# First attention: which engine multiplies the second head's probabilities by their reciprocal sums

## The chip, the cores and the metric

One Trainium2 chip, 8 cores, the same program on each with its own two of the 16 batch entries. The metric is the device time in microseconds of the slowest core for one execution; a kernel's figure is the median of its runs.

## The reference, cut to what matters

The computation is one self attention over 2 x 16 heads ("first attention"), then two cross attentions with 16 heads of 128 and an MLP. The change touches the softmax of the first attention:

```python
rq = q + r_w_bias[None, :, :, None]
score = jnp.einsum('bndi,bndj->bnij', rq, k) * SCALE
prob = jax.nn.softmax(score, axis=-1)              # 16 heads, 256 x 256 per batch entry and head
attn_vec = jnp.einsum('bnij,bndj->bndi', prob, v)
attn_out = jnp.einsum('od,bdl->bol', Wo, attn_vec.reshape(bsz, 1024, qlen)) + bo[None, :, None]
```

The kernel takes the softmax as exp(score - max), with the row sums accumulated by the same instruction, then a reciprocal, then a multiplication of the probabilities by it. That multiplication is called the normalisation here.

## The kernel before, in words

Each engine has its own program, written out by hand; they meet at semaphores only. The first attention runs in 16 steps (`UNITS`), step s = 2p + b for pair of heads p (0 to 7) and batch entry b (0, 1). The two heads of a pair are called A (x = 0) and B (x = 1). In step s the engines do this, in this order:

- TensorE: `scores0(s)` (12 matmuls, L968; it waits for the exponentials of step s-1), a projection job, `transposes0(s-1)` (8, L983; it waits for `normA_done`, `normB_done` of step s-1 and for the copies of step s-2 out of the same PSUM banks), `weighted0(s-2)` (8, L998), further projections, and in even steps `out_product0`. After step 15 come a projection and the last `transposes0(15)`.
- VectorE: the copy of A's transposed probabilities of step s-2 out of PSUM (L725, `pt_a`), in even steps `av_low` (L720), the two row maxima (L801), the low parts of q and k (L700, L704), its share of a weight piece's low part (L690), the two reciprocals (L810), the normalisation of A (L814, two instructions of 128 x 256, one for each 128 rows), and in the last steps the value evacuation (L715).
- ScalarE: the same copy for B (L517), the high part of a weight piece (L477), the four exponentials (L569).
- GpSimd: in step s its share of the low part of that step's weight piece (L417, after ScalarE's high part), and then the normalisation of B (L441, one instruction of 128 x 512 with a broadcast second operand), which waits for the reciprocal.

The order on VectorE around the change, in before (L808 to L818):

```python
for x in range(2):
    dve.wait_ge(exp0_done, 2 * s + x + 1)
    dve.reciprocal(rsum[x][:, b, :], sums[x][:, b, :]).then_inc(rec0_done, 1)
dve.wait_ge(rec0_done, 2 * s + 1)
for it in range(2):
    row = probs[0][b][:, it, :]
    ins = dve.tensor_scalar(row, row, rsum[0][:, b, it:it + 1], None, ALU.mult)
ins.then_inc(normA_done, 1)
```

After the 16 steps follow a bridge with the first layer norm (L584 and L824 on), two cross attentions of 20 steps each and the MLP. None of them uses the first attention's normalisation.

Of the kernel before, what the change touches and what calls it, by code (L numbers as in the profile page):

```python
# [23 lines left out]
ALU = mybir.AluOpType  # L24
# [3 lines left out]
P = 128  # L28
CORES = 8
B = 2  # L30
L = 256
# [48 lines left out]
def columns(piece, count=PIECE):  # L80

    return count // 2 if piece in HALVES else count
# [74 lines left out]
def build(nc, d, out):  # L157
    with ExitStack() as ctx:
        def sb(name, shape, dt=F32):
            return ctx.enter_context(nc.sbuf_tensor(name, shape, dt))  # L160
# [18 lines left out]
        probs = [[sb(f"p{x}{i}", [P, 2, L]) for i in range(2)] for x in "AB"]  # L179
        probsT = [[sb(f"pT{x}{i}", [P, 2, L]) for i in range(2)] for x in "AB"]  # L180
        nmax, sums, rsum = ([sb(f"{n}{x}", [P, 2, 2]) for x in "AB"] for n in ("nmax", "sums", "rsum"))
# [68 lines left out]
        def flat(tile):  # L250
            return tile.rearrange("p b l -> p (b l)")
# [10 lines left out]
        def param(ly, which, first=0, count=H):  # L262
            at = SMALL["params"][0] + H * (4 * ly + which) + first
            return small[:, at:at + count]

        def raw_of(piece):
            return raw[NUMBER[piece] % RAW_SLOTS]

        def hi_lo(piece):

            if piece[0] in HELD:
                i = LONG.index(piece) % LONG_SLOTS
                return long_hi[i], long_lo[i]
            i = SHORT.index(piece) % SHORT_SLOTS
            return short_hi[i], short_lo[i]
# [125 lines left out]
        @block.gpsimd  # L401
        def _(pool):
            pool.memset(eps[:], EPS).then_inc(const, 1)
            pool.memset(mean_w[:], 1.0 / P).then_inc(const, 1)
            pool.memset(ones[:], 1.0).then_inc(const, 1)

            def split(piece):

                if LO_DVE == PIECE:
                    return  # L410
                hi, lo = hi_lo(piece)
                cut = slice(columns(piece, LO_DVE), columns(piece))
                if HI_ACT > LO_DVE:
                    pool.wait_ge(split_hi_act, NUMBER[piece] + 1)
                if HI_ACT < PIECE:
                    pool.wait_ge(split_hi_dve, NUMBER[piece] + 1)
                pool.tensor_tensor(lo[:, cut], raw_of(piece)[:, cut], hi[:, cut].bitcast(F32), ALU.subtract).then_inc(split_lo_pool, 1)  # L417

            def add_bias(n):

                pool.wait_ge(out_bias_in, 16 * B * (n + 1))
                pool.wait_ge(xn_ready, B * (n + 1))
                pool.tensor_tensor(flat(X[:]), flat(X[:]), flat(out_bias[:]), ALU.add).then_inc(bias_added, 1)

            def bias_k(ly):

                if ly:
                    pool.wait_ge(s_done, H * ly)
                for b in range(B):
                    pool.tensor_copy(k_sb[:, :, b, P:P + 1], param(ly, BIAS_K).rearrange("p (h o) -> p h o", o=1)).then_inc(bias_k_ready, 1)  # L430

            for piece in SPLIT_AHEAD:
                split(piece)
            for s in range(UNITS):
                p, b = divmod(s, 2)
                for piece in SPLIT_SELF.get(s, []):
                    split(piece)

                pool.wait_ge(rec0_done, 2 * s + 2)
                factor = rsum[1][:, b, :].rearrange("p (i o) -> p i o", o=1).to_broadcast([P, 2, L])  # L440
                pool.tensor_tensor(probs[1][b][:], probs[1][b][:], factor, ALU.mult).then_inc(normB_done, 1)  # L441
                if s == SHIFT_STEP - 2:
                    pool.wait_ge(shift_rows_in, 32)
                    pool.tensor_tensor(shift_diff, shift_rows, shift_off, ALU.subtract).then_inc(shift_ready, 1)
                if s == 4:
                    bias_k(0)
            for piece in SPLIT_BRIDGE:
                split(piece)
            add_bias(0)
            for ly in range(LAYERS):  # L450
                for h in range(STEPS):
                    for piece in SPLIT_CROSS[ly].get(h, []):
                        split(piece)
                if ly == 0:
                    bias_k(1)
                    for piece in SPLIT_BETWEEN:
                        split(piece)
                add_bias(ly + 1)
# [218 lines left out]
        def _(dve):  # L677
# [14 lines left out]
            def evac(job):  # L692

                n, (kind, *at) = JOB[job], job
                bank = bank_of(n)
                if kind in ("q0", "k0"):
                    p = at[0]
                    if kind == "q0":
                        dve.wait_ge(q0_hi_ready, p + 1)
                        dve.scalar_tensor_tensor(flat4(q0_lo[p % 2][:]), bank[:], rwb[:, p:p + 1], flat4(q0_hi[p % 2][:]).bitcast(F32),  # L700
                                                 ALU.add, ALU.subtract).then_inc(q0_ready, 1)
                    else:
                        dve.wait_ge(k0_hi_ready, p + 1)
                        dve.scalar_tensor_tensor(flat4(k0_lo[p % 2][:]), bank[:], 0.125, flat4(k0_hi[p % 2][:]).bitcast(F32),  # L704
                                                 ALU.mult, ALU.subtract).then_inc(k0_lo_ready, 1)
                elif kind == "V":
                    ly, j = at
                    dve.wait_ge(proj_done, n + 1)
                    if ly:

                        dve.wait_ge(av_done, H * (ly - 1) + 2 * j + 2)
                    half, first = j // (H // 4), 256 * (j % (H // 4))
                    dve.wait_ge(shift_in[half], 16 * (ly + 1))
                    by = shift[half][:, first:first + 256].rearrange("p (o v) -> p o v", o=1).to_broadcast([P, B, 256])
                    dve.tensor_tensor(v_sb[:, :, 256 * j:256 * j + 256], bank[:].rearrange("p (b v) -> p b v", b=B), by,  # L715
                                      ALU.add).then_inc(v_ready, 1)

            def av_low(p):
                dve.wait_ge(av0_hi_ready, p + 1)
                dve.tensor_tensor(av_lo[:], AVB[:], av_hi[:].bitcast(F32), ALU.subtract).then_inc(av0_lo_ready, 1)  # L720

            def pt_a(u):
                dve.wait_ge(t0_done, 2 * u + 1)
                wait(dve, av0_done, u - 1)
                dve.tensor_copy(flat(probsT[0][u % 2][:]), TB[0][:]).then_inc(ptA_ready, 1)  # L725
# [67 lines left out]
            for s in range(UNITS):  # L793
                p, b = divmod(s, 2)
                if p >= 1:
                    pt_a(s - 2)
                if b == 0 and p >= 2:
                    av_low(p - 2)
                for x in range(2):
                    dve.wait_ge(s0_done, 2 * s + x + 1)  # L800
                    dve.tensor_reduce(nmax[x][:, b, :], SB[x][:].rearrange("p (i j) -> p i j", i=2), AX_X, ALU.max,  # L801
                                      negate=True).then_inc(max0_done, 1)
                for job in SELF_STEPS[s - 1] if s else []:
                    if job[0] in ("q0", "k0"):
                        evac(job)
                for piece in SPLIT_SELF.get(s, []):
                    split(piece)
                for x in range(2):  # L808
                    dve.wait_ge(exp0_done, 2 * s + x + 1)
                    dve.reciprocal(rsum[x][:, b, :], sums[x][:, b, :]).then_inc(rec0_done, 1)  # L810
                dve.wait_ge(rec0_done, 2 * s + 1)
                for it in range(2):
                    row = probs[0][b][:, it, :]
                    ins = dve.tensor_scalar(row, row, rsum[0][:, b, it:it + 1], None, ALU.mult)  # L814
                ins.then_inc(normA_done, 1)
                for job in SELF_STEPS[s]:
                    if job[0] == "V":
                        evac(job)  # L818
                if s == CONTEXT_STEP:
                    dve.wait_ge(c_hi_ready, 1)  # L820
                    dve.tensor_tensor(c_lo[:], c_raw[:], c_hi[:].bitcast(F32), ALU.subtract).then_inc(c_lo_ready, 1)
# [21 lines left out]
            for i in range(B * KT):  # L843
                ins = dve.tensor_scalar(diag[:, P * i:P * i + P], ident, rstd0[:, i:i + 1], None, ALU.mult)
# [413 lines left out]
```

## Time and profile before

| | before |
|---|---|
| median of 3 runs | 263.75 us (263.26 to 264.31) |
| profiled execution: time | 265.28 us |
| profiled execution: span of its slowest core (core 2) | 263.5 us |
| spans of the eight cores | 260.9 to 263.5 us |
| busy TensorE / VectorE / ScalarE / GpSimd | 250.5 / 197.4 / 189.5 / 97.2 us |
| first attention, steps 0 to 15 | about 19 to 105 us of the span |
| GpSimd, normalisation of B (L441) | 16 instructions, 17.1 us |
| VectorE, normalisation of A (L814) | 32 instructions, 22.1 us |

The profiled execution took 265.28 us, 1.78 us more than its slowest core's span, and 1.53 us more than the median. Spans and starts below are microseconds from the first instruction of core 2. A busy TensorE says little of its pauses, since the ends of matmuls are modelled; its pauses are read from the starts.

### The profile page before, as it was taken

The numbers are of one execution on the slowest core, as the hardware profiler recorded it, in microseconds if no ns is written. First come the engines' busy times: TensorE is split into PE (matmuls) and PEld (weight loads), VectorE is DVE, ScalarE is ACT, GpSimd is POOL, SyncE is SP. The second block draws the span as 40 slices with busy tenths as digits, with TensorE's granted clock in tenths as the row PEclk, the third lists the DMA queues.
The fourth block names the chain that finished last, engine by engine and source line by source line (L and its number), as shares of the span: only waits on it lengthen the run. The fifth ranks groups of instructions, "written<-read, shape, count | busy, mean of one in ns | idle before, by whom it ended". The sixth has DMA issues, their size and how long they took to land.

```text
span 263.5 us, 5724 instructions; the slowest of 8 cores (260.9 to 263.5 us)
## 1 busy us (share of the span) xinstructions
PE 250.5 (95%) x1966; PEld 224.9 (85%) x1966; DVE 197.4 (75%) x449; ACT 189.5 (72%) x493; POOL 97.2 (37%) x82
## 2 busy tenths in 40 slices
PE   6599999999999998999999999999989999999896
PEld 5588977787778676779899999999979999998795
DVE  1459998879788998549667878986846789986632
ACT  4469885878667885656887788955678889965480
POOL 1375454335132553422652223442625254510100
PEclk9688999999999999999999999999899989999999
DMA  6988244742120234162584632544734255800001
GB/s 154 261 211 234 85 133 124 96 94 87 75 74 9 80 104 137 27 215 80 152 243 96 167 144 85 162 162 94 143 123 162 81 180 165 96 2 0 2 1 40
DMA packets 10076, 30.18 MB, mean 115 GB/s; under 512 B 1120, under 2 KB 2880, under 8 KB 10048
## 3 DMA queue, kind: packets, MB, share of 16 engines
q1 hardware_dynamic: 9616, 28.25, 38.6%
q10 hardware_dynamic: 432, 1.57, 2.8%
q8 instruction: 16, 0.26, 0.4%
q14 instruction: 12, 0.10, 0.1%
HBM read 29.54 MB, written 0.28 MB: 113 GB/s over the span
## 4 chain that ended last, share of the span: by engine, by line
PE 67%; DVE 14%; ACT 9%; issue 6%; DMA 3%; SPq 0%; ACTq 0%; DVEq 0%
PE bank L146 16%; PE bank L148 13%; PE bank L147 13%; PE bank L998 5%; PE bank L968 5%; PE bank L983 4%; PE bank L1124 4%; PE bank L1043 4%; PE bank L1034 3%; DMA u_raw<-in_u 3%; DVE pA L814 2%; ACT v_sb L628 2%; ACT pB L569 1%; ACT long_hi L477 1%; DVE v_sb L715 1%
## 5 line engine op out<-in xcount | busy, mean ns | idle before, releaser
L417 POOL TENSOR_TENSOR short_lo<-raw,short_hi 128x576 fp32r<-128x576 f32 (+1 forms) x34 | 48.7, 1435 | 62.5 <-ACT short_hi L477 62.5
L417 POOL TENSOR_TENSOR long_lo<-raw,long_hi 128x576 fp32r<-128x576 f32 x17 | 25.6, 1504 | 42.7 <-ACT long_hi L477 42.6
L477 ACT ACTIVATE short_hi<-raw 128x1024 fp32r<-128x1024 f32 (+1 forms) x34 | 34.2, 1010 | 2.8 <-DMA raw<-in_w_halves 2.8
L628 ACT ACTIVATE v_sb<-bank,c_nmax 128x129 f32<-128x129 f32 x64 | 22.9, 364 | 14.8 <-DVE c_nmax L874 14.3
L690 DVE TENSOR_TENSOR short_lo<-raw,short_hi 128x448 fp32r<-128x448 f32 (+1 forms) x34 | 25.6, 753 | 3.5 <-ACT short_hi L477 3.5
L441 POOL TENSOR_TENSOR pB<-pB,rsumB 128x512 f32<-128x512 f32 x16 | 17.1, 1068 | 29.7 <-DVE rsumB L810 29.7
L569 ACT ACTIVATE pA<-bank,nmaxA 128x256 f32<-128x256 f32 x32 | 14.9, 470 | 12.8 <-DVE nmaxA L801 12.4
L146 PE MATMUL bank<-q0h,long_hi 128*128 128x256 f32 x64 | 20.9, 327 | 1.8 <-DVE v_sb L715 1.4
L814 DVE TENSOR_SCALAR pA<-pA,rsumA 128x256 f32<-128x256 f32 x32 | 22.1, 732 | 0.0
L777 DVE TENSOR_SCALAR v_sb<-v_sb,c_rsum 128x128 f32<-128x128 f32 x64 | 20.5, 361 | 1.1
L504 ACT ACTIVATE k_sb<-bank,small 128x256 f32<-128x256 f32 x32 | 13.4, 474 | 9.9 <-PE bank L148 9.7
L1124 PE MATMUL bank<-k_sb,v_sb 128*128 128x129 f32 x128 | 20.1, 280 | 0.2
L1043 PE MATMUL bank<-v_sb 128*128 128x128 f32 x128 | 19.8, 277 | 0.0
L146 PE MATMUL bank<-c_lo,short_hi 128*128 128x256 f32 x64 | 19.4, 303 | 0.0
L146 PE MATMUL bank<-long_lo,av_hi 128*128 128x256 f32 x64 | 18.6, 291 | 0.2 <-DVE av_lo L765 0.2
L146 PE MATMUL bank<-short_lo,c_hi 128*128 128x256 f32 x64 | 18.7, 292 | 0.0
L871 DVE COPY v_sb<-bank 128x256 f32<-128x256 f32 x32 | 13.5, 423 | 6.5 <-PE bank L1034 6.4
L622 ACT ACTIVATE av_hi<-bank,small 128x256 fp32r<-128x256 f32 x32 | 15.2, 475 | 4.3 <-PE bank L1043 4.3
L147 PE MATMUL bank<-c_hi,short_lo 128*128 128x256 f32 x64 | 18.2, 285 | 0.0
L147 PE MATMUL bank<-q0h,long_lo 128*128 128x256 f32 x64 | 18.2, 285 | 0.0
L148 PE MATMUL bank<-q0h,long_hi 128*128 128x256 f32 x64 | 18.2, 285 | 0.0
L765 DVE SCALAR_TENSOR_TENSOR av_lo<-bank,small,av_hi 128x256 fp32r<-128x256 f32 x32 | 15.3, 478 | 3.9 <-ACT av_hi L622 3.6
(162 smaller groups left out, 888.1 us busy)
## 6 DMA issues: line engine op xcount, KB each, us to landing
raw<-in_w SPq DMA_DIRECT2D x47, 512.0 KB, 3.9
raw<-in_w_halves SPq DMA_DIRECT2D x4, 256.0 KB, 5.6
v_sb<-shift_dram ACTq DMA_DIRECT2D x2, 512.0 KB, 6.2
u_raw<-in_out_biases SPq DMA_DIRECT2D x6, 128.0 KB, 8.7
shift<-shift_dram SPq DMA_DIRECT2D x1, 512.0 KB, 7.7
shift<-shift_dram ACTq DMA_DIRECT2D x1, 512.0 KB, 6.7
X<-in_x SPq DMA_DIRECT2D x1, 256.0 KB, 2.8
u_raw<-in_u SPq DMA_DIRECT2D x1, 256.0 KB, 6.7
```

The lines of the kernel that those rows point to most:

```text
L146: pe.matmul(out, w_hi, m_lo, start=start, stop=False, skip_group_check=skip)
L147: pe.matmul(out, w_lo, m_hi, start=False, stop=False, skip_group_check=skip)
L148: return pe.matmul(out, w_hi, m_hi, start=False, stop=stop, skip_group_check=skip)
L417: pool.tensor_tensor(lo[:, cut], raw_of(piece)[:, cut], hi[:, cut].bitcast(F32), ALU.subtract).then_inc(split_lo_pool, 1)
L477: act.activation(hi[:, cut], raw_of(piece)[:, cut], ACT.Copy).then_inc(split_hi_act, 1)
L569: ins = act.activation(probs[x][b][:, it, :], SB[x][:, L * it:L * it + L], ACT.Exp, bias=nmax[x][:, b, it:it + 1], accum_out=sums[x][:, b, ...
L628: ins = act.activation(cp[u % 3][:, b, :], SB[u % 2][:, 256 * b:256 * b + P + 1], ACT.Exp, bias=c_nmax[:, u % 3, b:b + 1], accum_out=c_sum ...
L690: dve.tensor_tensor(lo[:, cut], raw_of(piece)[:, cut], hi[:, cut].bitcast(F32), ALU.subtract).then_inc(split_lo_dve, 1)
L777: ins = dve.tensor_scalar(row, row, c_rsum[:, i, b:b + 1], None, ALU.mult)
L814: ins = dve.tensor_scalar(row, row, rsum[0][:, b, it:it + 1], None, ALU.mult)
L1043: ins = pe.matmul(weighted(u)[:, P * b:P * b + P], v_sb[:, b, P * (h - 3):P * (h - 3) + P], cpT[u % 2][:, b, :], start=True, stop=True)
L1124: ins = pe.matmul(SB[u % 2][:, 256 * b:256 * b + P + 1], q_sb[u % 2][:, b, :], k_sb[:, h - 1, b, :], start=True, stop=True)
```

## The change

GpSimd's normalisation of B (L441, with its wait for the reciprocals) goes. VectorE does it instead, behind that of A, in the form that A has: two instructions of 128 x 256 with one scalar for each row. `normB_done` is now raised by VectorE. VectorE's program is 32 instructions longer, GpSimd's 16 shorter; TensorE, ScalarE and the DMA queue keep their order, and only line numbers move. GpSimd no longer waits for anything of the softmax, so its weight pieces follow each other with ScalarE's high parts alone ahead of them.

```diff
@@ -436,9 +436,6 @@
                 for piece in SPLIT_SELF.get(s, []):
                     split(piece)
 
-                pool.wait_ge(rec0_done, 2 * s + 2)
-                factor = rsum[1][:, b, :].rearrange("p (i o) -> p i o", o=1).to_broadcast([P, 2, L])
-                pool.tensor_tensor(probs[1][b][:], probs[1][b][:], factor, ALU.mult).then_inc(normB_done, 1)
                 if s == SHIFT_STEP - 2:
@@ -808,11 +805,12 @@
                 for x in range(2):
                     dve.wait_ge(exp0_done, 2 * s + x + 1)
                     dve.reciprocal(rsum[x][:, b, :], sums[x][:, b, :]).then_inc(rec0_done, 1)
-                dve.wait_ge(rec0_done, 2 * s + 1)
-                for it in range(2):
-                    row = probs[0][b][:, it, :]
-                    ins = dve.tensor_scalar(row, row, rsum[0][:, b, it:it + 1], None, ALU.mult)
-                ins.then_inc(normA_done, 1)
+                for x in range(2):
+                    dve.wait_ge(rec0_done, 2 * s + x + 1)
+                    for it in range(2):
+                        row = probs[x][b][:, it, :]
+                        ins = dve.tensor_scalar(row, row, rsum[x][:, b, it:it + 1], None, ALU.mult)
+                    ins.then_inc((normA_done, normB_done)[x], 1)
```

The place on VectorE, step 14 of the first attention, in before (nmax are the negated row maxima, pA the probabilities of head A, pTA their transposed copy):

```order
L801 TENSOR_REDUCE nmaxA<-bank 128x2
L801 TENSOR_REDUCE nmaxB<-bank 128x2
L690 TENSOR_TENSOR short_lo<-raw,short_hi 128x448
L810 RECIPROCAL rsumA<-sumsA 128x2
L810 RECIPROCAL rsumB<-sumsB 128x2
L814 TENSOR_SCALAR pA<-pA,rsumA 128x256 x2
L715 TENSOR_TENSOR v_sb<-bank,shift 128x2x256
L725 COPY pTA<-bank 128x512
```

The same step on VectorE with the change:

```order
L798 TENSOR_REDUCE nmaxA<-bank 128x2
L798 TENSOR_REDUCE nmaxB<-bank 128x2
L687 TENSOR_TENSOR short_lo<-raw,short_hi 128x448
L807 RECIPROCAL rsumA<-sumsA 128x2
L807 RECIPROCAL rsumB<-sumsB 128x2
L812 TENSOR_SCALAR pA<-pA,rsumA 128x256 x2
L812 TENSOR_SCALAR pB<-pB,rsumB 128x256 x2
L712 TENSOR_TENSOR v_sb<-bank,shift 128x2x256
L722 COPY pTA<-bank 128x512
```

Two instructions on pB stand behind the two on pA, ahead of the value evacuation and of the copy pTA; nothing else moved.

The place on GpSimd, steps 1 to 4 (short_lo and long_lo are low parts of weight pieces; minus is before, plus the change):

```order
 L417 TENSOR_TENSOR long_lo<-raw,long_hi 128x576
-L441 TENSOR_TENSOR pB<-pB,rsumB 128x512
 L417 TENSOR_TENSOR short_lo<-raw,short_hi 128x576
-L441 TENSOR_TENSOR pB<-pB,rsumB 128x512
-L444 TENSOR_TENSOR v_sb<-v_sb 32x128
-L417 TENSOR_TENSOR short_lo<-raw,short_hi 128x576
-L441 TENSOR_TENSOR pB<-pB,rsumB 128x512
-L417 TENSOR_TENSOR short_lo<-raw,short_hi 128x576
-L441 TENSOR_TENSOR pB<-pB,rsumB 128x512
+L441 TENSOR_TENSOR v_sb<-v_sb 32x128
+L417 TENSOR_TENSOR short_lo<-raw,short_hi 128x576 x2
 L430 COPY k_sb<-small 128x16 x2
```

Of GpSimd's program only the instructions on pB are gone (L441 of the change is L444 of before).

## Rows read from the trace of the kernel before

**Rows 1.** The cores: span, mean granted TensorE clock

```profile
core 2: 263.5 us, clock 0.966
...
core 6: 260.9 us, clock 0.987
```

**Rows 2.** Busy time by stage: us, then PE, PEld, DVE, ACT, POOL busy (count), clock

```profile
30.00:85.00 55.00, 55.00 (x450) 43.66 (x449) 47.73 (x94) 42.62 (x120) 21.44 (x20) 1.00 0.33 83
85.00:105.00 20.00, 18.84 (x156) 14.45 (x155) 18.32 (x37) 15.52 (x46) 9.93 (x8) 1.00 0.32 106
```

**Rows 3.** The chain that ended last, step 7's and step 8's scores: start, us, what

```profile
55.64 0.91 PE bank L968 x12
...
60.07 0.91 PE bank L968 x12
```

**Rows 4.** Timeline of TensorE: start, us, then what; in brackets idle time and releaser

```profile
32.99 0.38 PE L998 MATMUL bank<-pTB,v_sb 128*64 128x256 f32 x1
33.30 0.39 PE L968 MATMUL bank<-k0l,q0h 64*128 64x256 f32 x2
...
91.86 0.38 PE L998 MATMUL bank<-pTB,v_sb 128*64 128x256 f32 x1
92.35 0.39 PE L968 MATMUL bank<-k0l,q0h 64*128 64x256 f32 x2
...
99.95 0.28 PE L148 MATMUL bank<-c_hi,short_hi 128*128 128x256 f32 x1
100.30 0.63 PE L983 MATMUL bank<-small,pA 128*128 128x128 f32 x4
...
103.70 0.28 PE L148 MATMUL bank<-short_hi,c_hi 128*128 128x256 f32 x1
104.95 0.63 PE L983 MATMUL bank<-small,pA 128*128 128x128 f32 x4 [0.97 <-DVE pTA L725]
```

**Rows 5.** Timeline of VectorE, steps 11 to 15

```profile
79.03 0.69 DVE L801 TENSOR_REDUCE nmaxA<-bank 128x2 f32<-128x512 f32 x1 [0.56 <-PE bank L968]
...
81.80 1.38 DVE L814 TENSOR_SCALAR pA<-pA,rsumA 128x256 f32<-128x256 f32 x2
...
84.91 0.67 DVE L801 TENSOR_REDUCE nmaxA<-bank 128x2 f32<-128x512 f32 x1
...
97.50 0.17 DVE L810 RECIPROCAL rsumB<-sumsB 128x2 f32<-128x2 f32 x1 [0.60 <-ACT pB L569]
97.58 1.38 DVE L814 TENSOR_SCALAR pA<-pA,rsumA 128x256 f32<-128x256 f32 x2
...
100.08 0.67 DVE L801 TENSOR_REDUCE nmaxA<-bank 128x2 f32<-128x512 f32 x1
...
102.83 1.38 DVE L814 TENSOR_SCALAR pA<-pA,rsumA 128x256 f32<-128x256 f32 x2
104.13 0.68 DVE L725 COPY pTA<-bank 128x512 f32<-128x512 f32 x1
```

**Rows 6.** Timeline of GpSimd, step 14's normalisation and step 15's weight piece

```profile
97.74 1.07 POOL L441 TENSOR_TENSOR pB<-pB,rsumB 128x512 f32<-128x512 f32 x1 [1.40 <-DVE rsumB L810]
98.98 1.43 POOL L417 TENSOR_TENSOR short_lo<-raw,short_hi 128x576 fp32r<-128x576 f32 x1 [0.17 <-ACT short_hi L477]
```

**Rows 7.** The instructions of line 814: durations min/median/max in ns, first and last start

```profile
L814 DVE TENSOR_SCALAR pA<-pA,rsumA x32: 331/732/1133, 22.9 to 103.1; 128x256 f32<-128x256 f32 x32
```

**Rows 8.** The chain that ended last, second normalisation instruction of step 14

```profile
97.83 1.13 DVE pA L814
```

**Rows 9.** Timeline of VectorE in the bridge: other runs of such instructions, GpSimd idle

```profile
116.64 0.88 DVE L844 TENSOR_SCALAR pB<-small,rstd 128x128 f32<-128x128 f32 x4
...
121.40 0.73 DVE L742 TENSOR_SCALAR pTA<-X,mv,rstd 128x256 f32<-128x256 f32 x2
```

**Rows 10.** The instructions of lines 844 and 742: durations min/median/max in ns

```profile
L844 DVE TENSOR_SCALAR pB<-small,rstd x4: 280/281/288, 116.6 to 117.2; 128x128 f32<-128x128 f32 x4
...
L742 DVE TENSOR_SCALAR pTA<-X,mv,rstd x6: 405/410/412, 121.4 to 246.6; 128x256 f32<-128x256 f32 x6
```

## The prediction, made before the changed kernel ran

> **What bounds the kernel now.** I read the cores first. The slowest, core 2, has a span of 263.5 us [rows 1]; the changed stage, the first attention, ends near 105 us of it. So the question is what its 16 steps wait for, and what of that the multiplication of B's probabilities holds up.
>
> In the busy times of 30 to 85 us TensorE is busy throughout, VectorE has 7.3 us of 55 idle and GpSimd is idle for more than half of it [rows 2]. A full TensorE row can hide pauses, so I looked at starts. In the chain of waits step 7's scores begin at 55.64 and step 8's at 60.07 us [rows 3], 4.43 us apart, and the chain between them stays on TensorE. The other odd steps from 3 to 11 without a value projection take 4.42 or 4.43 us too: TensorE's own work sets the pace up to step 12. A multiplication that ends sooner or later by some tenths changes nothing there. VectorE in step 11 still waits 0.56 us for scores [rows 5].
>
> In steps 12 to 15 this turns. TensorE's starts show small pauses. Its last value matmul and the next scores are 0.31 us apart where it is never held (32.99 to 33.30), but 0.49 before step 14's scores: 0.18 lost. A projection matmul takes 0.12 us of pace, yet the transposes at 100.30 follow the last such start by 0.35: 0.23 lost. The last transposes, at 104.95, follow 103.70 by 1.25: 1.13 lost, and they wait for the copy pTA on VectorE [rows 4]. Together TensorE has **1.54 us** of pauses there; all eight cores show the last one with 0.97 to 0.99 us of idle time.
>
> What holds it is one loop through two engines. From the normalisation of step 11 (81.80) to the maxima of step 12 (84.91), and so on to the copy at 104.13, VectorE works without a pause except where its second reciprocal waits for ScalarE's exponentials, which in turn wait for VectorE's maxima [rows 5]. So each delay on VectorE between a reciprocal and the next step's maxima is passed on. The normalisation of A lies exactly there.
>
> **Why that row is so long.** Two instructions of 128 x 256 take 1.38 us together, and the next instruction starts 1.30 after the first (102.83 to 104.13) [rows 5]. But the shortest of the 32 takes 331 ns and the longest 1133 [rows 7]. The chain has step 14's second one from 97.83, 0.25 us behind the first (97.58), for 1.13 us [rows 5, 8]. GpSimd's multiplication of B runs from 97.74 to 98.81 [rows 6]. The first of the pair starts ahead of GpSimd and is short; the second starts after it and ends 0.15 us behind it. The two engines hold each other up: VectorE's own work is some 0.5 us, and 0.8 are spent waiting for GpSimd's access to the memory.
>
> **The change part by part.**
> - *Removed: GpSimd's 16 multiplications*, 1.07 us each [rows 6]. By themselves worth nothing: GpSimd has idle time in every step. Their worth is that VectorE's second instruction is no longer held.
> - *Added: two instructions of 128 x 256 on VectorE a step*, with four in a row now. Their pace is not in this trace for four of that size, so I bound it. From below: four of 128 x 128 take 0.88 us with the last lasting 0.28, so they start 0.20 apart [rows 9, 10]. From above: two of 128 x 256 with two scalars each take 0.73 with 0.41 for the last, so 0.32 apart [rows 9, 10]. I take 0.25, the distance seen between two of this very instruction while nothing held the first. Four then occupy VectorE for 4 x 0.25 = 1.00 us until the next can start, against 1.30 now: **0.30 us less in each step**, with ends at 0.8 (0.50 less) and 1.28 (0.02 less).
> - *The added wait* on the second reciprocal costs nothing: it was issued before the first multiplication and takes 0.17 us [rows 5]. Nothing queues behind it that did not already wait for the pair.
> - *When the results come.* A is ready about 0.6 us after the start instead of 1.38, B about 1.1 instead of some 1.23 (GpSimd began 0.16 behind VectorE and took 1.07). Both of TensorE's conditions come earlier, none later.
> - *GpSimd's weight pieces* no longer queue behind a multiplication. In step 15 the piece starts 0.17 us after GpSimd fell idle, because ScalarE's high part was only just ready [rows 6]; it starts when ScalarE allows, as before. No weight transfer is released sooner by it than ScalarE releases it.
>
> **The sum.** Up to step 10 the saving falls into VectorE's idle time: nothing. Step 11's normalisation is the first whose end is passed on; with steps 12 to 15 that makes five: 5 x 0.30 = 1.50 us off the last copy pTA at 104.13. TensorE could start the last transposes at most 1.54 us earlier, so this just fits; it is the next to be late if VectorE gained more. I take **1.4 us**, a little under 1.50, since each of the five has to be handed through ScalarE and back without loss. Everything after 105 us hangs on those transposes on all engines and moves with them; ScalarE waited for no weight transfer there, so no transfer sets a new limit. The profiled execution's own time is 265.28 us for a span of 263.5, 1.53 above the median of 263.75. The sum would put that execution at 263.9 and its span at 262.1; against the median it is 263.75 - 1.4 = **262.35 us**.
>
> **A rule that would give more.** The row shows 0.25 us between two multiplications of 128 x 256 and 0.20 for 128 x 128 [rows 5, 8 to 10]. The Trainium skill, VectorE: DVE Perf Modes, section "The TRN2 errata — SBUF-src ops pay a fixed extra latency per instruction", gives an op from memory to memory 58 cycles plus the elements divided by the mode's factor at 0.96 GHz. With factor 2 that is an estimate of 0.19 us for 256 elements, 0.78 for four and 0.52 saved a step; five steps would give 2.6, cut to TensorE's 1.54: 262.2 us. For 128 elements it would say 0.13 where the trace has 0.20, so the measurement decides, and the sum above goes by the trace.
>
> **Rivals.**
> 1. *The pace is the upper bound.* Four in a row at 0.32 us take 1.28: nothing gained, 263.7 us. For it: no row has four of this size. Against it: the L742 instructions last 0.41 us each, these 0.33 when not held [rows 7, 10], so they are of another kind. Chance 0.09.
> 2. *Gained and given back in TensorE's clock.* Core 6 has 0.021 more of mean clock than core 2 and is 2.6 us shorter [rows 1]: 0.01 of the clock is worth some 1.2 us. If fewer pauses bring the clock down by 0.005 to 0.01 in the later stages, or one of the five handovers does not pass its saving on, 0.3 to 0.9 us are left: around 263.1 us. For it: the clock differs between dies for the same program. Against it: TensorE's work is the same, and 1.4 us in 263 is little. Chance 0.24.
> 3. *Slower: VectorE becomes the bound.* If the long second instruction were this operation's true pace in a row (the pair's 0.65 us for each), four would take 2.60 instead of 1.30. It decides as soon as the pace is above 0.325. Steps 11 to 15 would add 5 x 1.30 = 6.5 us, and the eleven before them 14.3 against 7.3 idle in 30 to 85 us, up to 7 more: 270 to 277 us. For it: the median of 732 ns. Against it: the shortest is 331, and the long ones end with GpSimd's. Chance 0.04.
> 4. *A weight piece holds the longer run.* A run of four on VectorE could meet GpSimd's share of a weight piece, 1.43 us long. In step 14 the run would last from 97.58 to 98.6, the piece begins at 98.98 [rows 5, 6]: 0.4 us apart, and ScalarE's high part, which releases it, moves with the exponentials. One meeting in the last steps would cost up to 1.4 us and cancel the gain: 263.75 us. The Trainium skill, SBUF — State Buffer, section "Who interferes with whom", has such VectorE operations and GpSimd take a shared pair of ports for a whole instruction, the later one blocked; by that rule, with which the 1133 ns row agrees, every added multiplication is one more that can be blocked. Chance 0.04.
>
> **How the numbers follow.** My forecast has 0.59; 262.35 us is its time, with its own range of 261.8 to 262.9 from paces of 0.20 (cut by TensorE's pauses) to 0.27 and the scatter of medians. Half a per cent, 1.32 us, is about what a measurement of this kernel can tell from no change; the line is at 262.43, close to the forecast. So of the forecast's 0.59 some 0.43 falls below it, and rival 2's small end adds 0.04: faster 0.47. The rest of the forecast, rivals 1, 2 and 4 give 0.47 for within 0.5%. Slower: rival 3 and 0.02 of unknown, 0.06. The range takes in the forecast, rivals 1, 2 and 4 with the scatter of 0.5 us seen between runs: 261.3 to 263.9.
>
> **What would show it.** Right: VectorE's four multiplications start 0.25 us apart, none near 1.1 us, and take 1.05 to 1.1 in all; the idle time ahead of the last transposes falls from 0.97 to below 0.3 us; they start near 103.5 on core 2 if its early steps run alike; steps up to 11 keep 4.43 us. Wrong: a pace above 0.3 (rival 1), a pace of 0.65 with VectorE's idle time gone (rival 3), a multiplication that ends with a GpSimd weight piece (rival 4), or a stage from 105 us to the end that is longer by more than 0.5 us at a lower clock (rival 2).

## The result and the profile after

The changed kernel takes 262.62 us (median of 9 runs, 261.73 to 262.82), before 263.75 (9 runs): 1.1 us less. The ratio of the runs is 0.9953, 95% interval 0.9940 to 0.9965, so 0.47% less. Executions in which one die ran at a lower clock are left out of all ratios and medians here and below. The profiled execution took 261.73 us, with spans of 258.5 to 259.9.

The cores of the profiled execution (span, mean granted TensorE clock):

```profile
core 0: 259.9 us, clock 0.980
core 1: 258.5 us, clock 1.000
```

Its best cores are at full clock, which none was in the profile before [rows 1]. The difference of the two slowest spans, 3.6 us, is therefore only in part the change's. I compare instead the **stage**: from the first scores matmul of step 0 to the out-product matmul behind the last transposes, on cores whose clock is full in it. Before it is 86.86 to 86.89 us (cores 4 to 7), with the change 85.52 to 85.57 (all eight): **1.32 us less**. The first and the last matmul of the stage, before (core 6) and with the change (core 0):

```profile
18.59 0.39 PE L968 MATMUL bank<-k0l,q0h 64*128 64x256 f32 x2
105.45 0.50 PE L146 MATMUL bank<-av_lo,long_hi 128*128 128x512 f32 x1
...
17.92 0.38 PE L966 MATMUL bank<-k0l,q0h 64*128 64x256 f32 x2
103.49 0.50 PE L146 MATMUL bank<-av_lo,long_hi 128*128 128x512 f32 x1
```

From there to the end, the cores at full clock need 155.4 to 155.5 us with the change; before, core 6 needed 155.5. This remainder is a coarser measure than the stage: in later profiles single cores at full clock needed 154.6 us for it. So nothing is seen to be given back behind the stage, to within some tenths of a us.

VectorE's timeline of the changed kernel, steps 14 and 15 (start, us, what, in brackets idle time and releaser):

```profile
93.03 1.08 DVE L687 TENSOR_TENSOR short_lo<-raw,short_hi 128x448 fp32r<-128x448 f32 x1
...
94.52 0.17 DVE L807 RECIPROCAL rsumB<-sumsB 128x2 f32<-128x2 f32 x1 [0.33 <-ACT pB L566]
94.61 0.60 DVE L812 TENSOR_SCALAR pA<-pA,rsumA 128x256 f32<-128x256 f32 x2
95.12 0.61 DVE L812 TENSOR_SCALAR pB<-pB,rsumB 128x256 f32<-128x256 f32 x2
95.64 0.69 DVE L712 TENSOR_TENSOR v_sb<-bank,shift 128x512 f32<-128x512 f32 x1
...
99.61 0.60 DVE L812 TENSOR_SCALAR pA<-pA,rsumA 128x256 f32<-128x256 f32 x2
100.12 0.61 DVE L812 TENSOR_SCALAR pB<-pB,rsumB 128x256 f32<-128x256 f32 x2
100.65 0.69 DVE L722 COPY pTA<-bank 128x512 f32<-128x512 f32 x1
```

Two multiplications now take 0.60 us where they took 1.38 [rows 5]; four of them free the engine 1.03 to 1.04 us after their start (94.61 to 95.64, 99.61 to 100.65) where two needed 1.30. The durations of all 64 (min/median/max in ns):

```profile
L812 DVE TENSOR_SCALAR pA<-pA,rsumA x32: 332/346/357, 21.7 to 99.9; 128x256 f32<-128x256 f32 x32
L812 DVE TENSOR_SCALAR pB<-pB,rsumB x32: 343/349/353, 22.2 to 100.4; 128x256 f32<-128x256 f32 x32
```

None is near the 1133 ns of before [rows 7]. TensorE's timeline around the places of its three pauses:

```profile
89.65 0.38 PE L996 MATMUL bank<-pTB,v_sb 128*64 128x256 f32 x1
89.96 0.39 PE L966 MATMUL bank<-k0l,q0h 64*128 64x256 f32 x2
...
97.56 0.28 PE L148 MATMUL bank<-c_hi,short_hi 128*128 128x256 f32 x1
97.68 0.60 PE L981 MATMUL bank<-small,pA 128*128 128x128 f32 x4
...
101.06 0.28 PE L148 MATMUL bank<-short_hi,c_hi 128*128 128x256 f32 x1
101.48 0.63 PE L981 MATMUL bank<-small,pA 128*128 128x128 f32 x4
```

The distances are 0.31, 0.12 and 0.42 us, where they were 0.49, 0.35 and 1.25 [rows 4]: two pauses are gone, 0.30 us of the third is left. TensorE still waits there for the copy pTA: the copy ends at 101.34 us (100.65 + 0.69), the transposes start at 101.48. Distances of scores from step 3 to step 13 are those of before within 0.01 us.

The busy times by stage (us, then PE, PEld, DVE, ACT, POOL):

```profile
30.00:85.00 55.00, 55.00 (x448) 43.02 (x447) 45.74 (x115) 42.44 (x122) 11.26 (x10) 1.00 0.35 83
85.00:103.50 18.50, 18.36 (x155) 14.21 (x153) 16.89 (x42) 14.62 (x41) 4.28 (x3) 1.00 0.35 115
```

From 30 to 85 us GpSimd is busy for 11.3 us instead of 21.4, and VectorE, with more instructions, for 45.7 instead of 47.7 [rows 2]. (These are the slowest cores of the two profiles. Step 0 starts at 19.09 us before and at 17.92 with the change, so the windows do not hold quite the same work.)

### The profile page after: what moved, and what is told of

The parts are those of the page before. It is cut to its first block, busy times and chain, and to the rows that moved or that the text cites. A ratio compares the mean times of both kernels' runs of the same rounds, so it can differ in the third digit from the quotient of the medians.

```text
span 259.9 us, 5740 instructions; the slowest of 8 cores (258.5 to 259.9 us)
## 1 busy us (share of the span) xinstructions
PE 248.0 (95%) x1966; PEld 222.7 (86%) x1966; DVE 195.5 (75%) x481; ACT 189.5 (73%) x493; POOL 80.8 (31%) x66
## 4 chain that ended last, share of the span: by engine, by line
PE 61%; DVE 17%; ACT 11%; issue 8%; DMA 2%; SPq 0%; ACTq 0%; DVEq 0%
PE bank L146 15%; PE bank L148 12%; PE bank L147 12%; PE bank L996 4%; PE bank L966 4%; PE bank L981 4%; PE bank L1122 3%; ACT v_sb L625 3%; PE bank L1041 2%; PE bank L1032 2%; DMA u_raw<-in_u 2%; ACT av_hi L619 2%; DVE av_lo L762 2%; ACT pB L566 2%; DVE v_sb L774 1%
## 5 line engine op out<-in xcount | busy, mean ns | idle before, releaser
L687 DVE TENSOR_TENSOR short_lo<-raw,short_hi 128x448 fp32r<-128x448 f32 (+1 forms) x34 | 25.4, 748 | 3.2 <-ACT short_hi L474 3.2
L774 DVE TENSOR_SCALAR v_sb<-v_sb,c_rsum 128x128 f32<-128x128 f32 x64 | 21.4, 376 | 1.1
L147 PE MATMUL bank<-short_hi,c_lo 128*128 128x256 f32 x64 | 18.3, 286 | 0.0
L148 PE MATMUL bank<-short_hi,c_hi 128*128 128x256 f32 x64 | 18.2, 285 | 0.0
L474 ACT ACTIVATE long_hi<-raw 128x1024 fp32r<-128x1024 f32 x17 | 18.0, 1060 | 0.0
```

The source lines that it names most:

```text
L147: pe.matmul(out, w_lo, m_hi, start=False, stop=False, skip_group_check=skip)
L148: return pe.matmul(out, w_hi, m_hi, start=False, stop=stop, skip_group_check=skip)
L474: act.activation(hi[:, cut], raw_of(piece)[:, cut], ACT.Copy).then_inc(split_hi_act, 1)
L687: dve.tensor_tensor(lo[:, cut], raw_of(piece)[:, cut], hi[:, cut].bitcast(F32), ALU.subtract).then_inc(split_lo_dve, 1)
L774: ins = dve.tensor_scalar(row, row, c_rsum[:, i, b:b + 1], None, ALU.mult)
```

## The experiments

Two theories stood against each other. **Loop theory:** the gain is what VectorE saves between a step's reciprocals and the next maxima; it is saved because GpSimd no longer holds its second multiplication, and it counts in steps 11 to 15 only. **GpSimd theory:** the gain is GpSimd's: less to do, B and the weight pieces sooner, in all steps.

In the table, "VectorE freed after" is the time from the start of the first multiplication in one of the last steps to the start of VectorE's next instruction of another kind.

| kernel | VectorE freed after | stage at full clock | ratio to before |
|---|---|---|---|
| before | 1.30 us | 86.87 us | |
| the change | 1.04 | 85.55 | 0.9953 |
| from step 11 on alone | 1.04 | 85.60 | (one run) |
| steps 0 to 10 alone | 1.30 at the end | 86.86 | 1.0007 |
| one multiplication more | 1.30 | 86.92 | 1.0012 |
| GpSimd behind head A | 0.51 | 85.24 | 0.9944, 0.9953 |
| GpSimd half of head B | 1.14 | 86.01 | 0.9973 |
| GpSimd beside, to no use | 1.83 | 92.65 | 1.0179 |
| from step 12 on | 1.04 | 85.86 | (one run) |
| step 15 alone | 1.04 there | 86.64 | (one run) |

### Which steps count

```diff
+                if not (s >= 11):
                     pool.wait_ge(rec0_done, 2 * s + 2)
...
+                if s == 11:
+                    dve.wait_ge(normB_done, 11)
+                for x in range(2 if s >= 11 else 1):
```

This is the change with one condition more. The next three kernels have another condition in its place, `s < 11`, `s >= 12` and `s >= 15`; the wait of step 11 moves to step 12 or 15 with it, and `s < 11` needs none.

> VectorE normalises both heads in steps 11 to 15 alone; GpSimd keeps head B in steps 0 to 10. Measured by the stage: from the first scores matmul of step 0 to the out-product matmul behind the last transposes, on cores whose clock is full there (before 86.87 us, the change 85.55). Loop theory (the gain is the 0.26 us that VectorE saves between a step's second reciprocal and the next maxima, and it counts from step 11 on): the stage is 85.5 to 85.6 us, the whole gain of 1.3, and the time 1.1 to 1.4 us below before. GpSimd theory (the gain is spread over the 16 instructions taken off GpSimd, whose weight pieces and results come sooner in every step): 5/16 of it, a stage of about 86.45 and a time 0.4 us below before.

Measured: stage 85.60 us on both cores at full clock in it, so 1.27 of the 1.32 us come from five steps. The time adds only its direction: one run that counts, 264.37 us, against a median of 266.34 for before on the same chip (16 runs). (The wait in step 11 keeps the two raisers of `normB_done` in order.)

> The opposite part: VectorE normalises both heads in steps 0 to 10, GpSimd head B in steps 11 to 15. Loop theory: in steps 0 to 10 TensorE's own work sets the pace, so the stage stays at 86.8 to 86.9 us, the idle time ahead of the last transposes at 0.9 to 1.0 us, and the time within 0.3 us of before. GpSimd theory: 11/16 of the gain, a stage of about 85.95, a time 0.8 us below before.

Measured: stage 86.86 us on the two cores at full clock, ratio 1.0007 (0.9983 to 1.0030). The pause before the last transposes is the one of before, from TensorE's timeline of core 4:

```profile
103.13 0.63 PE L985 MATMUL bank<-small,pA 128*128 128x128 f32 x4 [0.98 <-DVE pTA L726]
```

Eleven steps without GpSimd's multiplication give nothing, where 11/16 of the gain was to be expected from the GpSimd theory. That rules it out.

> VectorE normalises both heads in steps 12 to 15 only, GpSimd head B in steps 0 to 11: does step 11 count as the fifth? Loop theory as predicted (five steps, 0.26 us each): the stage from the first scores matmul to the out-product matmul behind the last transposes is 0.26 longer than with step 11 (85.55 to 85.60), so 85.8 to 85.9 us at full clock. If step 11's saving falls into VectorE's idle time after all, it is 85.6.

Measured: 85.84 to 85.91 us on all cores of one execution, 0.26 more than with step 11 (85.60). Step 11 counts as the fifth.

> VectorE normalises both heads in step 15 only, GpSimd head B in all others. Loop theory: one of the five parts of the gain, 0.26 us: stage 86.6 us at full clock, 0.7 us idle ahead of the last transposes (before 0.98). If most of the gain came from the last step alone, where TensorE visibly waits, the stage would be near 85.6.

Measured: 86.60 to 86.67 us in one execution, some 0.24 less than before; the pause on the slowest core is

```profile
103.53 0.63 PE L987 MATMUL bank<-small,pA 128*128 128x128 f32 x4 [0.76 <-DVE pTA L726]
```

The last step, where TensorE visibly waits, makes one fifth of the gain; the other four arrive there through the loop.

### Is it VectorE's time

```diff
                     ins.then_inc((normA_done, normB_done)[x], 1)
+                dve.tensor_scalar(v_sb[:, 1, 1536:1792], X[:, 0, :], rsum[1][:, b, 1:2], None, ALU.mult)
```

> The change with one multiplication of 128 x 256 more on VectorE in each step, behind the four, into a place that nobody reads; it waits for nothing. Loop theory: the run takes five times 0.26 us, each step from 11 on is 0.26 longer, the stage is 86.8 to 86.9 us and the time is back within 0.3 us of before. GpSimd theory: GpSimd has no part in it and VectorE has idle time in most steps, so the stage stays at 85.5 to 85.7 and the time at that of the change.

Measured: 86.91 and 86.93 us on the cores at full clock, ratio 1.0012 (0.9984 to 1.0039). VectorE in step 14:

```profile
96.26 0.60 DVE L812 TENSOR_SCALAR pA<-pA,rsumA 128x256 f32<-128x256 f32 x2
96.77 0.61 DVE L812 TENSOR_SCALAR pB<-pB,rsumB 128x256 f32<-128x256 f32 x2
97.30 0.34 DVE L814 TENSOR_SCALAR v_sb<-X,rsumB 128x256 f32<-128x256 f32 x1
97.56 0.68 DVE L712 TENSOR_TENSOR v_sb<-bank,shift 128x512 f32<-128x512 f32 x1
```

One multiplication of 0.26 us a step, on which nobody waits, takes the whole gain back. A and B are ready as early here as in the change (1.12 us after the first start), and GpSimd has as little to do. So neither of these is the gain; it is five times the time for which VectorE is occupied.

### Who held whom

```diff
                 pool.wait_ge(rec0_done, 2 * s + 2)
+                pool.wait_ge(normA_done, s + 1)
```

> The kernel before with one wait more: GpSimd begins head B only when VectorE has ended head A. The two no longer overlap, B is ready about 0.5 us later than before (1.7 us after VectorE's start instead of 1.2). Loop theory with the two engines holding each other up: VectorE's pair takes 0.60 us instead of 1.38 and frees the engine 0.78 us sooner in each step; the stage falls to TensorE's own limit, 85.3 to 85.5 us, as good as the change or 0.1 to 0.2 better, though GpSimd keeps all 16 instructions. GpSimd theory (what counts is when B is ready and what GpSimd has to do): the stage is 86.9 to 87.4, no faster than before, and the time up to 0.5 us above it.

> GpSimd with head B behind VectorE's head A, again, to be compared with the change on one chip. Loop theory: from the scores of step 12 to the out-product matmul 22.93 us as in its first trace, 0.3 below the change, and a time of 1.3 to 1.6 us below before; against the change 0.1 to 0.4 us better, which may be too little to tell by the time alone.

Measured: ratios 0.9944 (0.9911 to 0.9977) and 0.9953 (0.9931 to 0.9975); the second beside the change on one chip. Its stage is 85.22 to 85.25 us on all eight cores of the second profile, 0.31 below the change and 1.63 below before, a little more than the 0.1 to 0.2 that I expected against the change. From the scores of step 12 to the out-product matmul it is 22.92 us in both profiles. VectorE and GpSimd in step 14 of the first profile:

```profile
96.69 0.60 DVE L815 TENSOR_SCALAR pA<-pA,rsumA 128x256 f32<-128x256 f32 x2
97.20 0.69 DVE L716 TENSOR_TENSOR v_sb<-bank,shift 128x512 f32<-128x512 f32 x1
...
97.43 1.04 POOL L442 TENSOR_TENSOR pB<-pB,rsumB 128x512 f32<-128x512 f32 x1 [1.71 <-DVE pA L815]
```

GpSimd has all its 16 multiplications, B is ready 1.78 us after VectorE's start instead of 1.23, and the kernel is as fast as the change. The wait added shows no cost, and the overlap that it removes had cost 0.79 us of VectorE a step (0.51 until the next instruction instead of 1.30). B is ready later than before and the kernel is faster, so within this range the time at which B is ready is not what counts. Here TensorE has no pause left before the last transposes, which start 0.12 us behind the matmul ahead of them, so VectorE's further 0.53 us a step buy only 0.31 in all.

> The changed kernel again, on the chip of the two experiments beside it. All theories: 1.1 to 1.3 us below before, each step from 12 on as in its first trace (from the scores of step 12 to the out-product matmul behind the last transposes 23.25 us, before 24.5).

Measured: ratio 0.9954 (0.9934 to 0.9973), stage 85.51 to 85.56 us. The time alone doesn't tell it from GpSimd behind head A; the stage does.

GpSimd's share halved (VectorE takes A and the second row block of B; TensorE's waits follow):

```diff
-                factor = rsum[1][:, b, :].rearrange("p (i o) -> p i o", o=1).to_broadcast([P, 2, L])
-                pool.tensor_tensor(probs[1][b][:], probs[1][b][:], factor, ALU.mult).then_inc(normB_done, 1)
+                factor = rsum[1][:, b, 0:1].to_broadcast([P, L])
+                pool.tensor_tensor(probs[1][b][:, 0, :], probs[1][b][:, 0, :], factor, ALU.mult).then_inc(normB_done, 1)
...
+                row = probs[1][b][:, 1, :]
+                dve.tensor_scalar(row, row, rsum[1][:, b, 1:2], None, ALU.mult).then_inc(normA_done, 1)
```

> GpSimd multiplies half of head B (128 x 256), VectorE head A and then the other half. Loop theory: VectorE's second instruction is held only as long as GpSimd's shorter one lasts, some 0.5 to 0.6 us; its longest is 0.6 to 0.7 us instead of 1.13; the next instruction follows 1.05 to 1.10 us after the first. The gain is near that of the change: 23.2 to 23.4 us from the scores of step 12 to the out-product matmul. If GpSimd's instruction did not hold VectorE's, and the 1.13 us were the second instruction's own, it would stay at 1.13, the third would come on top, and the distance would be 24.5 or more.

Measured: ratio 0.9973 (0.9955 to 0.9991), stage 85.99 to 86.03 us. The lines of step 14:

```profile
95.80 0.95 DVE L814 TENSOR_SCALAR pA<-pA,rsumA 128x256 f32<-128x256 f32 x2
96.68 0.34 DVE L818 TENSOR_SCALAR pB<-pB,rsumB 128x256 f32<-128x256 f32 x1
96.94 0.68 DVE L715 TENSOR_TENSOR v_sb<-bank,shift 128x512 f32<-128x512 f32 x1
...
95.96 0.65 POOL L441 TENSOR_TENSOR pB<-pB,rsumB 128x256 f32<-128x256 f32 x1 [1.22 <-DVE rsumB L810]
```

and of the whole run:

```profile
L814 DVE TENSOR_SCALAR pA<-pA,rsumA x32: 332/528/707, 22.6 to 101.1; 128x256 f32<-128x256 f32 x32
```

GpSimd's instruction is 0.42 us shorter (0.65 for 1.07), VectorE's longest 0.43 shorter (0.707 for 1.133): between these two cases the held time follows GpSimd's duration one for one. GpSimd's half took more than half, so the engine is free after 1.14 and not 1.05 to 1.10 us. From the scores of step 12 to the out-product matmul it is 23.69 to 23.72 us, outside the 23.2 to 23.4 that I expected: the mechanism held, the size was missed. The gain by the count is 5 x 0.16 = 0.8 us, measured 0.86.

GpSimd busy beside the change, with no data in common:

```diff
+                pool.wait_ge(rec0_done, 2 * s + 2)
+                same = flat(z_hi[:]).bitcast(F32)
+                wait(pool, aside, s)
+                pool.tensor_tensor(v_sb[:, 1, 1024:1536], same, same, ALU.mult).then_inc(aside, 1)
```

> The change, and GpSimd multiplies 128 x 512 of other data into a place that nobody reads, released where head B's multiplication was. Nobody waits for it. Loop theory with the two engines holding each other up: VectorE's second of four instructions is again 1.13 us long, the run of four frees the engine 1.8 us after its start (1.04 in the change, 1.30 before), each step from 11 on is 0.78 longer than in the change: 27 us or so from the scores of step 12 to the out-product matmul, a time 2 to 4 us above before. If only data dependencies counted, it would be the time of the change.

Measured: ratio 1.0179 (1.0147 to 1.0210), some 4.7 us above before, from two runs. The stage is 92.6 to 92.7 us on all eight cores. VectorE's and then GpSimd's lines, first of step 15, then of step 14:

```profile
107.11 1.38 DVE L817 TENSOR_SCALAR pA<-pA,rsumA 128x256 f32<-128x256 f32 x2
108.41 0.60 DVE L817 TENSOR_SCALAR pB<-pB,rsumB 128x256 f32<-128x256 f32 x2
108.94 0.67 DVE L727 COPY pTA<-bank 128x512 f32<-128x512 f32 x1
...
107.27 1.07 POOL L443 TENSOR_TENSOR v_sb<-z_hi 128x512 f32<-128x512 f32 x1 [4.19 <-DVE rsumB L812]
...
101.47 1.77 DVE L817 TENSOR_SCALAR pB<-pB,rsumB 128x256 f32<-128x256 f32 x2
103.15 0.68 DVE L717 TENSOR_TENSOR v_sb<-bank,shift 128x512 f32<-128x512 f32 x1
...
101.56 1.52 POOL L418 TENSOR_TENSOR short_lo<-raw,short_hi 128x576 fp32r<-128x576 f32 x1 [0.17 <-ACT short_hi L479]
```

The two instructions share no data. GpSimd's start still waits for the reciprocal, but VectorE waits for nothing of GpSimd's multiplication, and the 1.38 us are there again. From the scores of step 12 to the out-product matmul it is 28.31 to 28.34 us, in the change 23.25. Expected was "27 us or so"; the five longer runs make 5 x 0.79 = 3.95 us of the 5.06, and the rest is one more meeting: in step 14 the pair on B meets the weight piece and frees the engine after 1.68 instead of 0.53 us. The time was also above the 2 to 4 us that I expected, since steps 1, 3 and 4 grew by 2.0 us in all. I had taken it that such delays stay hidden behind TensorE up to step 10; at 0.79 us a step they do not everywhere.

## Why the prediction was right, and where it was off

- *TensorE's own work sets the pace up to step 12, VectorE's part of the loop after:* right. The change in the first eleven steps gives nothing, in the last five 1.27 of 1.32 us, with 0.26 for step 11 and 0.24 for step 15.
- *The second multiplication is held by GpSimd:* right, and shown from three sides, by half the instruction, by the same instruction on other data, and by one behind the other.
- *Four at 0.25 us:* the mis-sized term. They start 0.26 apart and occupy VectorE for 1.04 us; saved are 0.26 a step and not 0.30. The end of the four, expected at 1.05 to 1.1 us, is at 1.12 for the same reason. Five of them make 1.30, the stage shows 1.32, of which 1.29 lie behind the scores of step 12. I had added up 1.50 and taken 1.4, with 0.1 off for losses in being handed through ScalarE. There were no such losses. The deduction was made for a wrong reason and happened to cover half of the error in the pace; that the forecast time came so close is in part luck.
- *TensorE's pauses bound the gain at 1.54:* nearly. Where VectorE saves 0.79 a step, the stage gains 1.63. The idle time ahead of the last transposes, forecast below 0.3 us where it was 0.97, is 0.14 (from 101.06 + 0.28 to 101.48). On the other scale, that of the starts, 0.30 are left of 1.13.
- *The transposes near 103.5 on core 2:* they start at 101.33, 3.62 us earlier than before. The condition of like early steps failed: step 0 began 1.28 us sooner, and the first steps took 1.0 us less at full clock, where the mean granted clock from 18 to 30 us was 0.86 before. The rest is the change's 1.32.
- *Everything behind moves with them:* 155.4 to 155.5 us from the out-product matmul on, as before. The clock rival is not seen at work. A part of it as large as 0.2 us could not be seen in the times, though: 1.32 us lies within their interval, 0.9 to 1.6.
- *The rule that would give more* did not hold: in all 16 steps the four start 0.25 to 0.27 us apart. The Trainium skill, VectorE: DVE Perf Modes, section "The TRN2 errata — SBUF-src ops pay a fixed extra latency per instruction", had led to an estimate of 0.19 us; the measurement decides.
- *Rival 4,* a weight piece meeting the run: not in the change, where no multiplication is longer than 0.357 us. But its mechanism is real, at 1.15 us a meeting, in the kernel with GpSimd busy beside it. The Trainium skill, SBUF — State Buffer, section "Who interferes with whom", has the later engine blocked for the whole instruction; the 1.38 us beside other data and the 1.77 us agree.
- *The line at half a per cent,* 262.43 us, lay between the forecast (262.35) and the measured median (262.62). The chances for the two sides were equal, 0.47 each, so the side on which the result fell confirms nothing.

## What to carry to other kernels

Before asking which engine should do a piece of work, look for one that holds the other: the same instruction at 331 and at 1133 ns, the long ones ending with an instruction of the other engine. The cure may be to move the work, or only to let one begin behind the other: one wait more was as good here as 16 instructions moved. And a pause at the end of a chain is paid in all the steps that feed it: count the steps in which the engine waits for nothing outside the loop, and multiply.

## What was not expected of the hardware

- GpSimd's 128 x 256 took 0.65 us where 128 x 512 takes 1.07: by these two sizes, 0.23 us of it do not shrink with the columns. With no multiplication of VectorE beside it, 128 x 512 takes 1.04.
- The cure has an echo. VectorE now reaches its share of a weight piece in step 14 while GpSimd still works on its own (core 0):

```profile
92.22 1.42 POOL L417 TENSOR_TENSOR short_lo<-raw,short_hi 128x576 fp32r<-128x576 f32 x1 [3.62 <-ACT short_hi L474]
```

L687 at 93.03 takes 1.08 us. The same instruction took 0.80 in that step before, and takes 0.61 to 0.63 where GpSimd is not at work before it. It costs nothing here because 0.33 us of waiting for ScalarE are left behind it.
- In these traces the engine that starts second is the one that is held, and that can be GpSimd too. Behind the last step VectorE begins its share 0.04 us ahead of GpSimd, and there GpSimd's takes 1.86 us instead of 1.42:

```profile
104.16 0.63 DVE L687 TENSOR_TENSOR short_lo<-raw,short_hi 128x448 fp32r<-128x448 f32 x1 [0.72 <-ACT short_hi L474]
104.20 1.86 POOL L417 TENSOR_TENSOR short_lo<-raw,short_hi 128x576 fp32r<-128x576 f32 x1 [6.76 <-ACT short_hi L474]
```
